# Linear attention: context made features-first, squares and numerators made tokens-first, without transposes

### What does this kernel compute?

```python
def softmax_kernel(data, proj, is_query):          # data: b h s d, proj: 64 x 16
    data_normalizer = data.shape[-1] ** (-0.25)
    ratio = proj.shape[0] ** (-0.5)
    data_dash = einsum('bhsd,md->bhsm', data_normalizer * data, proj)
    diag = 0.5 * data_normalizer ** 2 * sum(data * data, axis=-1, keepdims=True)
    stab = max(data_dash, axis=-1) if is_query else max(data_dash, axis=(-2, -1))
    return ratio * (exp(data_dash - diag - stab) + 1e-4)

q, k, v = split_heads(x @ Wq), split_heads(x @ Wk), split_heads(x @ Wv)
qp, kp = softmax_kernel(q, proj, True), softmax_kernel(k, proj, False)
k_sum = sum(kp, axis=2)
d_inv = 1.0 / einsum('bhsm,bhm->bhs', qp, k_sum)
ctx = einsum('bhsm,bhsd->bhmd', kp, v)
out = einsum('bhsm,bhmd,bhs->bhsd', qp, ctx, d_inv)   # then @ Wo
```

### What does the change do?

The sums of squares are made with the tokens on the partitions at once: a slice of the squared projections (96 x 105) is the weights and a 96 x 6 table of heads moves. The context is made with the features of two heads (128) on the partitions: the key features are the weights and the values of two heads (64 columns) move. Numerators and denominators come out with tokens on the partitions: the query features (128 x 105) are the weights and the block-diagonal context of two heads (64 columns) moves. The transposes ss, ctxT and ndT, their PSUM jobs and the ScalarE evictions ssT, cT and nd go away; VectorE copies the context's diagonal blocks straight from the product, and divides each token tile as before. The slots of the schedule are adapted.

```diff
--- before.py
+++ after.py
@@ -47,9 +47,9 @@
 
 FIRST_A = ["xT", "xT4", "q0", "q1", "k0", "k1", "v", "v4"]
 NEXT_A = (
-    ["ssT", "ss"] + [f"mq{t}" for t in range(TT)] + [f"mk{t}" for t in range(TT)] + ["shift"]
-    + [f"fk{t}" for t in range(TT)] + [f"fq{p}" for p in range(H // 2)] + ["ctx", "ctxT"]
-    + [f"nd{g}" for g in range(NG)] + [f"ndT{t}" for t in range(TT)] + ["aT", "aT4", "wo", "wo4"]
+    ["ss"] + [f"mq{t}" for t in range(TT)] + [f"mk{t}" for t in range(TT)] + ["shift"]
+    + [f"fk{t}" for t in range(TT)] + [f"fq{p}" for p in range(H // 2)] + ["ctx"]
+    + [f"nd{t}" for t in range(TT)] + ["aT", "aT4", "wo", "wo4"]
 )
 EARLY_B = ["yT", "yT4", "Q0", "Q1", "K0", "K1", "V", "V4"]
 HIDDEN = [f"g{f}" for f in range(HID // 128)]
@@ -93,12 +93,11 @@
 
 
 AT = {"ln1": 115, "xn": 118, "xT": 0.5, "xT4": 0.6, "q0": 1, "q1": 2, "k0": 2, "k1": 2, "v": 2, "v4": 2.5, "ss": 7,
-      "top": 24, "shift": 28, "ctx": 67, "ctxT": 69, "aT": 77, "aT4": 77.8, "wo": 78.6, "wo4": 82.56, "ln2": 82.56,
+      "top": 24, "shift": 28, "ctx": 67, "aT": 77, "aT4": 77.8, "wo": 78.6, "wo4": 82.56, "ln2": 82.56,
       "u": 87.06, "ln3": 87.06, "router": 93.86, "prob": 99.26, "y": 99.36, "exps": 99.36, "mq0": 12, "mq1": 13,
       "mq2": 14, "mq3": 16, "mq4": 17, "mk0": 21, "mk1": 22, "mk2": 23, "mk3": 23, "mk4": 24, "fk0": 34, "fk1": 36.5,
       "fk2": 40, "fk3": 41.65, "fk4": 43.3, "fq0": 45.5, "fq1": 47.15, "fq2": 48.8, "fq3": 50.45, "fq4": 52.1,
-      "fq5": 52.1, "nd0": 70, "nd1": 71, "nd2": 72, "ndT0": 73, "ndT1": 73.8, "ndT2": 74.6, "ndT3": 75.4,
-      "ndT4": 76.2, "load": 84}
+      "fq5": 52.1, "nd0": 70, "nd1": 71.5, "nd2": 73, "nd3": 74.5, "nd4": 76, "load": 84}
 SPREAD = {"norm": 0.5, "router": 1.5, "ranks": 1}
 
 
@@ -156,7 +155,7 @@
 
         ident = sb("ident", [128, 128])
         ident_b = sb("ident_b", [128, 128], BF16)
-        head_of = sb("head_of", [CH, 2, 2 * DH])
+        head_of = sb("head_of", [CH, CH // DH])
         neg_half = sb("neg_half", [TP, TT])
         wq_s, wk_s, wv_s, wo_s = (sb(f"w{n}_s", [CH, 2, C]) for n in "qkvo")
         w1_s = sb("w1_s", [CH + 1, 2, FC1])
@@ -328,11 +327,11 @@
                     link(pool.affine_select(out=ident[:, :], in_=ident[:, :], compare_op=ALU.not_equal, fill=1.0,
                                             base=0, pattern=[[-1, 128]], channel_multiplier=1))
                     link(pool.tensor_copy(ident_b[:, :], ident[:, :]))
-                    link(pool.memset(head_of[:, :, :], 1.0))
-                    link(pool.affine_select(out=head_of[:, :, :], in_=head_of[:, :, :], compare_op=ALU.is_ge, fill=0.0,
-                                            base=0, pattern=[[CH, 2], [-DH, 2 * DH]], channel_multiplier=1))
-                    link(pool.affine_select(out=head_of[:, :, :], in_=head_of[:, :, :], compare_op=ALU.is_ge, fill=0.0,
-                                            base=DH - 1, pattern=[[-CH, 2], [DH, 2 * DH]], channel_multiplier=-1))
+                    link(pool.memset(head_of[:, :], 1.0))
+                    link(pool.affine_select(out=head_of[:, :], in_=head_of[:, :], compare_op=ALU.is_ge, fill=0.0,
+                                            base=0, pattern=[[-DH, CH // DH]], channel_multiplier=1))
+                    link(pool.affine_select(out=head_of[:, :], in_=head_of[:, :], compare_op=ALU.is_ge, fill=0.0,
+                                            base=DH - 1, pattern=[[DH, CH // DH]], channel_multiplier=-1))
                     link(pool.memset(neg_half[:, :], -0.5))
                     link(pool.memset(tie[:, :, :], TINY))
 
@@ -375,9 +374,7 @@
         fk_nd = sb("fk_nd", [128, TT * H * M])
         prow = fk_nd[0:TP, 0:K * E].rearrange("p (k e) -> p k e", e=E)
         fk = fk_nd[0:TP, :].rearrange("p (t f) -> p t f", t=TT)
-        nd = fk_nd[:, 0:NG * KP].rearrange("p (g c) -> p g c", g=NG)
-        cT = sb("cT", [128, NG, 2 * M])
-        ctx_d = sb("ctx_d", [128, NG, 128])
+        ctx_d = sb("ctx_d", [128, H // 2, 4 * DH])
         den = sb("den", [TP, 2, TT, H])
         u = sb("u", [TP, TT, C])
         ym = sb("ym", [TP, TT, C + 1])
@@ -402,7 +399,6 @@
         va = sb("va", [TP, TT, H, 2 * DH])
         pT = sb("pT", [TP, 2, GH, KP])
         sq = pT[0:CH, 0, :, :].rearrange("p (i g) c -> p i g c", g=2)
-        ssT = pT[0:64, 1, 3, :]
         part_b = [w.bitcast(BF16).rearrange("p (k g c) -> p k g c", k=NPART, g=2) for w in (
             gT_w[0:CH, 2 * KP:5 * KP], pT[0:CH, 1, 0:3, :].rearrange("p a c -> p (a c)"))]
         mxh = sb("mxh", [TP, H, TT, 2])
@@ -661,21 +657,15 @@
                             yield AT[name]
                             project_rows(name, wv_s, 0, xT)
 
-                        yield AT["ss"] - 1
-                        k = begin("ssT")
-                        pe.wait_ge(q["sq"], 4)
-                        for half in range(2):
-                            for g in range(2):
-                                for i in range(2):
-                                    ins = pe.matmul(ps[32 * i:32 * (i + 1), k + half, 0:W2C], head_of[:, g, :],
-                                                    sq[:, i, g, W2C * half:W2C * (half + 1)],
-                                                    start=(g == 0), stop=(g == 1))
-                        end(ins, "ssT")
                         yield AT["ss"]
                         k = begin("ss")
-                        taken(pe, "ssT")
-                        for t in range(TT):
-                            ins = pe.transpose(ps[0:TP, k, 64 * t:64 * (t + 1)], ssT[:, cols(t)], ident[0:64, 0:64])
+                        pe.wait_ge(q["sq"], 4)
+                        for t in range(TT):
+                            for i in range(2):
+                                for g in range(2):
+                                    c0 = 2 * H * t + H * i + H // 2 * g
+                                    ins = pe.matmul(ps[0:TP, k, c0:c0 + H // 2], sq[:, i, g, cols(t)], head_of[:, :],
+                                                    start=True, stop=True)
                         end(ins, "ss")
 
                         for i, (src, pre) in enumerate(((pq, "mq"), (pk, "mk"))):
@@ -714,40 +704,25 @@
                         k = begin("ctx")
                         taken(pe, "v4")
                         pe.wait_ge(q["eps_k"], TT)
-                        for g in range(NG):
+                        for p in range(H // 2):
                             for t in range(TT):
-                                for j in range(GH):
-                                    h = GH * g + j
-                                    ins = pe.matmul(ps[32 * j:32 * (j + 1), k, M * g:M * (g + 1)],
-                                                    vp[:, t, h, :], fk[:, t, M * h:M * (h + 1)],
-                                                    start=(t == 0), stop=(t == TT - 1))
+                                ins = pe.matmul(ps[:, k, 4 * DH * p:4 * DH * (p + 1)], fk[:, t, 2 * M * p:2 * M * (p + 1)],
+                                                vp[:, t, 2 * p:2 * p + 2, :].rearrange("p h c -> p (h c)"),
+                                                start=(t == 0), stop=(t == TT - 1))
                         end(ins, "ctx")
-                        yield AT["ctxT"]
-                        k = begin("ctxT")
-                        taken(pe, "ctx")
-                        for g in range(NG):
-                            ins = pe.transpose(ps[:, k, 128 * g:128 * (g + 1)], cT[:, g, :], ident[:, :])
-                        end(ins, "ctxT")
-
-                        for g in range(NG):
-                            yield AT[f"nd{g}"]
-                            if g == 0:
-                                taken(pe, "ctxT")
-                            pe.wait_ge(q["eps_q"], 2 * (g + 1))
-                            k = begin(f"nd{g}")
-                            for i in range(2):
-                                for j in range(2):
-                                    ins = pe.matmul(ps[M * j:M * (j + 1), k + i, 0:W2C],
-                                                    ctx_d[:, g, M * j:M * (j + 1)],
-                                                    fq[:, 2 * g + j, W2C * i:W2C * (i + 1)], start=True, stop=True)
-                            end(ins, f"nd{g}")
-                        for t in range(TT):
-                            yield AT[f"ndT{t}"]
+
+                        for t in range(TT):
+                            yield AT[f"nd{t}"]
                             if t == 0:
-                                taken(pe, f"nd{NG - 1}")
-                            turn_nd(f"ndT{t}", t, nd)
+                                taken(pe, "ctx")
+                                pe.wait_ge(q["eps_q"], H // 2)
+                            k = begin(f"nd{t}")
+                            for p in range(H // 2):
+                                ins = pe.matmul(ps[0:TP, k, 4 * DH * p:4 * DH * (p + 1)], fq[:, p, cols(t)], ctx_d[:, p, :],
```

(36 more changed lines are left out.)

### What does the profiler show before the change?

One profiled execution on the slowest core, in us unless ns is written; L12 is line 12 of the kernel. 1 busy time (PEld: TensorE's weight loads), 2 busy tenths in 40 slices (PEclk: granted clock), 3 DMA queues, 4 the chain that ended last, 5 costly groups with the idle time before them and its releaser, 6 DMA issues. The chain is left out here.

```text
span 2015.4 us, 25766 instructions
## 1 busy us (share of the span) xinstructions
PE 1413.1 (70%) x9552; PEld 960.6 (48%) x9552; DVE 1048.1 (52%) x3123; ACT 603.2 (30%) x1497; POOL 424.6 (21%) x283
## 2 busy tenths in 40 slices
PE   0005636798768876897859877897769876883697
PEld 0004425555545554655635556555545654553445
DVE  3742083555635662656536663566355563666181
ACT  0001203153314512253314512351315431450244
POOL 4751322211203121301203120401212120310000
PEclk9996557589676977598756977598758966697779
DMA  3615009000640019001730027001910065000500
GB/s 118 162 57 82 9 27 151 11 2 27 102 76 3 28 35 144 2 8 37 113 50 2 27 58 121 2 10 36 141 22 1 27 95 82 3 9 19 81 1 10
DMA packets 84339, 100.32 MB, mean 50 GB/s; under 512 B 12561, under 2 KB 77693, under 8 KB 83366
## 3 DMA queue, kind: packets, MB, share of 16 engines
q1 hardware_dynamic: 78298, 89.16, 25.5%
q0 software_dynamic: 4608, 4.66, 0.8%
q10 hardware_dynamic: 1300, 4.70, 0.6%
HBM read 70.21 MB, written 27.32 MB: 48 GB/s over the span
## 5 line engine op out<-in xcount | busy, mean ns | idle before, releaser
L1273 DVE TENSOR_REDUCE mxh<-ps 105x1 f32<-105x263 f32 x960 | 357.4, 423 | 348.8 <-PE ps L769 343.1
L769 PE MATMUL ps<-sk,sa 112*105 112x263 bf16 x960 | 296.8, 391 | 131.8 <-DMA sk<-part_d 106.6
L984 ACT ACTIVATE pT<-ps 105x263 f32<-105x263 f32 x960 | 306.5, 397 | 195.2 <-PE ps L794 193.0
L769 PEld LDWEIGHTS ps<-sk,sa 112*105 112x105 bf16 x960 | 135.7, 161 | 275.9 <-issue 147.8
L794 PE MATMUL ps<-sa,sk 115*105 115x263 bf16 x960 | 231.0, 316 | 12.4 <-ACT pT L984 6.8
L621 PE MATMUL ps<-yT_nd,w_s 96*128 96x263 f32 (+3 forms) x640 | 205.7, 487 | 19.7 <-ACT gT_w L885 14.9
L1238 DVE SCALAR_TENSOR_TENSOR unread<-fk_nd,pr,tie 105x525 bf16<-105x525 f32 x160 | 180.3, 1194 | 18.8 <-issue 17.4
L611 PE MATMUL ps<-ident,xn 105*96 105x105 f32 x160 | 27.0, 329 | 210.5 <-PEq L1317 177.1
L621 PEld LDWEIGHTS ps<-yT_nd,w_s 96*128 96x128 f32 (+3 forms) x640 | 143.1, 231 | 64.3 <-issue 21.1
L794 PEld LDWEIGHTS ps<-sa,sk 115*105 115x105 bf16 x960 | 124.1, 137 | 89.1 <-ACT pT L984 77.8
L808 PE MATMUL ps<-pT,va 105*32 105x263 f32 x1920 | 141.2, 414 | 5.2 <-ACT pT L984 5.2
(11 more groups left out here) (155 smaller groups left out, 1816.9 us busy)
## 6 DMA issues: line engine op xcount, KB each, us to landing
pq<-part_d SPq DMA_DIRECT2D x56, 197.2 KB, 6.6
pk<-part_d SPq DMA_DIRECT2D x56, 197.2 KB, 8.5
sa<-part_d SPq DMA_DIRECT2D x56, 197.2 KB, 6.5
sk<-part_d SPq DMA_DIRECT2D x56, 197.2 KB, 7.7
part_d<-work SPq DMA_DIRECT2D x48, 197.2 KB, 6.2
fk_nd<-prob_row SPq DMA_DIRECT2D x8, 861.3 KB, 5.2
part_d<-gT_w SPq DMA_DIRECT2D x24, 197.2 KB, 5.9
part_d<-pT SPq DMA_DIRECT2D x24, 197.2 KB, 8.6
```

What stands on the lines that cost most here:

```text
L769: pe.matmul(ps[0:TP, a_bank["s1", item], 0:n], sa[0:SK, h, cols(t)], sk[0:SK, h, W2C * half:W2C * half + n], start=True, stop=True).then_i ...
L984: act.activation(pT[:, n % 2, i % GH, W2C * half:W2C * (half + 1)], ps[0:TP, a_bank["s2", 2 * i + half], 0:W2C], ACT.Exp, scale=DH ** -0.5 ...
L1273: dve.tensor_reduce(mxh[:, h, t, half:half + 1], ps[0:TP, a_bank["s1", item], 0:W2C - half], AX.X, ALU.max).then_inc(q["s1_free"], 1)
```

### How fast was the old version?

| | before |
|---|---|
| time, median of 3 (lowest to highest) | 2015.78 us (2013.12 to 2024.49) |
| span of the profiled execution | 2015.4 us |
| mean granted TensorE clock (1.0 is 2.4 GHz, 0.5 is 1.2 GHz) | 0.763 |
| PE busy | 1413.1 us (70%), 9552 instructions |
| PE weight loads busy | 960.6 us (48%) |
| DVE busy | 1048.1 us (52%) |
| ACT busy | 603.2 us (30%) |
| POOL busy | 424.6 us (21%) |

### What did the forecast say?

TensorE was taken to bound both places changed. With 7 to 8 rounds, 8 x 1.2 us (context stage) + 7 x 3.5 us (squares) = 34 us more gave 2048 us, slower, range 2000 to 2090 us.

### Faster or slower?

The kernel now needs 3.0% more time.

The changed kernel took 2079.36 us (median of 6, 2061.14 to 2089.92) against 2015.62 us for the kernel before (median of 6, 2007.49 to 2029.93): ratio 1.0296, 95% interval 1.0236 to 1.0356, slower. The profiled execution of after is the shortest of the six, 2061.14 us.

What follows compares the result with a forecast made beforehand.

Steps and rivals of the forecast that it cites:

- What sets a product's length: Context and numerator stage: weight loads set the pace, at most 0.11 us per 128-column load, about 0.095 us per 105-column load.
- The size of the context stage: Context and numerator stage: about 2.2 us more TensorE work, some 1 us returned, net +1.2 us per round.
- The old work: Context and numerator stage before the change: 1.88 + 0.49 + 3 x 1.11 + 5 x 0.58 = 8.6 us per round.
- The new work: Context and numerator stage after the change: 5.7 us numerators plus 3.6 to 6.6 us context, 9.3 to 12.3 us together.
- One microsecond: Context and numerator stage: some 1 us returns per round as short waits for ScalarE between the jobs go away.
- The squares' term: Round's head: 40 passes delay the projections by 6.5 us, an earlier full clock returns perhaps 3 us, net +3.5 us.
- the 6.5 us forecast: Before projections Q and K: 40 passes of 7.6 us replace 1.14 us of transposes, +6.5 us.
- the way to the other side: Round's head: busy DMA queue makes later projections free, small f32 loads overlap better; ends near 2002 us; chance of faster 0.18.
- the 3 us that were forecast: Projections Q and K: busier TensorE gets full clock earlier, returning perhaps 3 us of their 10.27 us.

### Why the direction and range were right and the terms were not

**The main cause.** The context in its new form makes the kernel slower, alone: with the old context put back beside the new squares (the sums of squares per head) and the new numerators it took 0.9976 of the time before (0.9943 to 1.0009), and with the old numerators put back but the new context kept 1.0299, as much as the full change (1.0296). Its 60 records, each with its own load of 128 f32 weight columns, hold TensorE for 6.64 us at full clock, where 120 records in four column groups of the array had held it for 1.81 us. TensorE has little idle time in this stage (2.0 of 18.5 us before), so the difference is paid in full: from the context to the transposes of the attention output it is 23.4 us instead of 18.5 us, 4.9 us in each of the six stages at full clock (the seventh is told below); in the very first context, which runs at 1.2 GHz in both kernels, 6.6 us (29.6 against 23.0). The new context by itself costs more than that: with the old one put back the stage took 17.9 us instead of 23.4, 5.4 us less, and with the old numerators put back instead it took 23.9 us, so the new numerators return 0.6 us a stage.

**What sets a product's length** was predicted rightly: the load, not the moving columns. Each product took 6.64 / 60 = 0.111 us with 128 weight columns; with 64 of them 3.64 / 60 = 0.061 us, and with 32 instead of 64 moving columns the loads kept their pace (38 against 37 in 4.00 us at full clock). The Trainium skill, "TensorE: Matmul & The Clock Gate", section "LDWEIGHTS (loading the stationary operand)", gives a load of P columns P / 1.2 ns whatever its rows; worked out from it, an estimate, that is 107 ns for 128 columns and 53 ns for 64. At full clock the traces come near it for these f32 loads, with 0.111 and 0.061 us for load and product together; at 1.2 GHz they do not, as the 60 products with 128 weight columns of the first context took 13.06 us there, 0.22 us each, twice the page's figure. The old context's 120 records, with 32 weight columns each, took 0.015 us each (1.81 / 120). A quarter of 0.111 us would be 0.028 us, an estimate of the load of 32 columns, so by this estimate neighbouring records overlapped; they lay in four different column groups of the array. The same page, section "Part 3: Packing small matmuls — row/col tiling", describes such tiles, which run at the same time in one array; this is what the change gave up.

**The size of the context stage was wrong**: 1.2 us a round forecast, 4.9 us measured. The numerators came as forecast; what was mis-sized is the context. Three parts of the sum failed:

- The old work was put at 8.6 us by adding the durations of ten groups of records. Each duration holds the tail of its last product (one product of these groups lasts 0.22 to 0.39 us by itself), in which the next group already runs. By the distance from a group's start to the next group's start it was 1.81 + 0.33 + 3 x 1.04 + 5 x 0.41 = 7.3 us.
- The new work was put at 9.3 to 12.3 us, and came at the upper end: 6.64 + 5.62 = 12.3 us. The context was taken at 0.06 to 0.11 us a product and is 0.11 us; for the lower end no row was given. The numerators were taken at 5.7 us and are 5.6 us. So 5.0 us more, not 2.2.
- One microsecond was to come back from waits that vanish. They did not: between the context and the transposes TensorE was idle for 2.0 us before (0.18 + 0.21 + 0.20 + 0.20 + 0.26 + 0.91) and for 2.4 us after (0.82 + 0.59 + 0.26 + 0.26 + 0.45). Three waits of 0.20 us for ScalarE went, but the waits for VectorE's score maxima grew from 0.18 to 1.41 us (0.82 + 0.59).

**The squares' term was wrong**: the 40 products of the new sums of squares, which stand ahead of the projections Q and K, were to cost 3.5 us a round, and no cost could be measured. By themselves they took 7.0 us (1241.39 - 1234.42), where 7.6 us were forecast. The new squares alone on the kernel before took 1.0015 of its time (0.9982 to 1.0048). They do delay the projections Q and K, from 3.6 to 9.5 us after the feed-forward transposes, near the 6.5 us forecast; but the first score, which waits for the parts of Q and K (their bf16 pieces) to travel through DRAM, comes only 1.0 us later (44.6 against 43.6 us), and that is not seen in the time. In the kernel before, the first parts were sent right behind the last loads of the linear attention's parts and took 5.9 us to land (median of 24 stores); sent 3.6 us later in the changed kernel, they took 2.6 us. From their issue to the next loads the DMA share was 0.86 before and 0.53 after in the middle round. That the fuller queue is what made them slow before is the reading of these numbers; no run changed the queue alone. A DMA queue that is still busy was named in the prediction as the way to the other side, and it held for the first 40 products. It ends there: with the squares made twice, Q started 7.1 us later again, the first score 8.0 us later, and the kernel took 53 us more. The clock gave back less than the 3 us that were forecast: projections Q and K took 9.27 us instead of 10.27 us in the middle round, and the 7 us of squares in front of them ran at 1.2 GHz throughout.

**The clock was not in the sum.** In one of seven rounds of the profiled execution the clock fell to 1.2 GHz behind the new context and the stage lasted 29.9 us instead of 23.4; in the kernel before it never fell there. It goes with the new context: with the old numerators put back and the new context kept it fell behind the context in four of seven rounds, for 1.5 to 1.6 us each, and with the old context put back in none of seven. A context that moves 32 columns instead of 64 made it worse: the clock fell inside the context in all seven rounds, without a gap in TensorE's records, the stage took 32.4 us in the mean, and the kernel 1.0564 of the time before. With 64 weight columns and 64 moving columns it stayed at 1.00 through the stage in all seven. What in such a context brings the clock down, and why it does so in some rounds only, stays open.

**The sum of after:** 6.6 + 11.4 (the round in which the clock fell, 29.9 - 18.5) + 6 x 4.9 = 47.4 us, against 44.0 us between the spans of the two profiled executions; the other stretches differ by 3 us in sum, in both directions. The medians lie 63.7 us apart. The profiled execution is the shortest of its six; the four longer ones (2078 to 2090 us) have a mean granted clock of 0.753 to 0.766, the two shorter ones (2061 and 2064 us) 0.773 and 0.763. Three more rounds with a fallen clock would make the rest if each cost 6.5 us; in the run with the old numerators put back such a round cost only 1.6 us. There is no trace of the slower executions, so this last part, some 20 us of the 64, is argued and not shown.

So the direction and the range were met, but partly by luck: 24.5 of the 34 us forecast were to come from the squares, which cost nothing measurable. The context stage made up for it at four times its forecast size, together with the clock, which was not in the sum.

### What carries over to other kernels?

Before a product is turned around, count the weight loads on TensorE's critical stage: in these runs a product that moved fewer columns than it loaded was as long as its load (0.11 us for 128 f32 columns), and transposes and evictions saved elsewhere do not pay for 60 such loads in place of 120 small ones that four column groups shared. Read the occupancy of a pipelined engine from start to start of groups, not from their durations. Where a stretch ends on a DMA, delay its start once by a few microseconds on paper, and ask whether the queue was full then: here the first 6 us were free, and the next 7 us cost 8.

### What did the runs show of the hardware that had not been expected?

- The granted clock of TensorE can fall to 1.2 GHz while its records stand back to back. With 128 columns loaded and 32 moved per product, it fell inside the context in seven rounds of seven, and the stage took 32.4 us in the mean instead of 23.4 us at full clock. With 128 and 64 it fell behind the context, once in seven rounds of the changed kernel and in four of seven with the old numerators put back. With 64 and 64 columns, and with the old context, it never fell there.
- It can also stay low under such work: through 15 us of squares (80 products, 105 columns loaded and 6 moved each, PE 15.0 and PEld 14.9 us busy in the window) it was 0.50, and over the projections behind them it was 0.66 in the mean.
- Doing less of a kind of work (32 instead of 64 moving columns) made the kernel 51 us slower than the full change. In the profiled executions the context stages, in which the clock was down, hold 57 of the 66 us between the spans.
